# Value projection as three products of halves, and a new order of transpositions around the tokens' one

### Which function is being tuned?

```python
query = hidden_states @ Wq                       # (2, 2048, 640)
keyt, valt = enc @ Wk, enc @ Wv                  # 124 text tokens
hs = _mha(query, keyt, valt)                     # 8 heads of 80
ca_q1 = einsum('btc,th->bch', ca, Wq_ca)[:, indices, :]   # from the 4 last tokens
ca_hs1 = _mha(ca_q1, residual, residual)         # queries over all 2048 rows of x
ca_q2 = ca_hs1 @ Wq
ca_hs2 = _mha(ca_q2, ca @ Wk_ca, ca @ Wv_ca)
out = (hs + ca_hs2) @ Wout + b_out + residual
```

### What was edited?

GpSimd makes high and low halves of the text context, right after the keys' low halves, and of the value weights, between the first and the second normalisation of the text probabilities. `wv_lo` lies where `wv` lay, `wv_hi` behind it over rows of `xT` that have been used by then. Each half of the values is then nine fp32r matmuls of 320 columns in place of three fp32 ones; the whole first half stands ahead of the last `scores`, the whole second half behind it, and ScalarE copies both before any transposed unit. The output weights' halves move later on GpSimd. `probs_T(2)` moves from behind `tokens_T` to ahead of it and into bank 4; `probs_T(3)` moves from the second loop (`LATE[0]`) to right behind `tokens_T`. Behind the loop `probs_T(6)` stands between the last two sums, `probs_T(7)` ahead of the transposition of the sums. VectorE writes the maximum twice, once straight into `as_`, in place of a copy.

```diff
-LATE = {0: 3, 1: 4, 5: 5}
+LATE = {1: 4, 5: 5}
-T_BANK = (5, 1, 5, 4, 5, 5, 1, 2)
+T_BANK = (5, 1, 4, 5, 4, 5, 1, 2)
...
+            def context_halves():
+                pool.wait_ge(wkca_s, 32)
+                nc.gpsimd.tensor_tensor(ctx_hi[:, :, :], ctxT[:, :, 0:NK], one[:, :].unsqueeze(2).broadcast_to([P, CT, NK]), ALU.mult).then_inc(ctxh_made, 1)
+                pool.wait_ge(ctxh_made, 1)
+                nc.gpsimd.tensor_tensor(ctx_lo[:, :, :], ctxT[:, :, 0:NK], ctx_hi[:, :, :].bitcast(F32), ALU.subtract).then_inc(ctxl_made, 1)
+            def value_weights():
+                pool.wait_ge(wv_s, 16)
+                pool.wait_ge(c_ps, 4)
+                for c in range(CT):
+                    nc.gpsimd.tensor_tensor(wv_hi[:, c, :], wv[:, c, :], one[:, :].broadcast_to([P, H]), ALU.mult).then_inc(wvh_made, 1)
+                for c in range(CT):
+                    pool.wait_ge(wvh_made, c + 1)
+                    nc.gpsimd.tensor_tensor(wv_lo[:, c, :], wv[:, c, :], wv_hi[:, c, :].bitcast(F32), ALU.subtract).then_inc(wvl_made, 1)
...
             keys_rest(1)
+            context_halves()
...
             normed(0)
+            value_weights()
+            normed(1)
             wout_hi(0)
             wout_hi(1)
-            normed(1)
-            for j in range(2, KT):
-                wout_hi(j)
             normed(2)
             pool.wait_ge(aTs_made, 1)
             normed(3)
-            for j in range(KT):
+            wout_rest(0)
+            wout_rest(1)
+            for j in range(2, KT):
+                wout_hi(j)
                 wout_rest(j)
... ScalarE
             value_half(0)
+            value_half(1)
             probs_T(0)
...
             probs_T(1)
-            value_half(1)
... VectorE
+            nc.vector.tensor_reduce(as_[:, :, TOP].bitcast(F32R), mpart[:, :, :], AX.X, ALU.max).then_inc(mh_made, 1)
             nc.vector.tensor_reduce(mraw[:, :], mpart[:, :, :], AX.X, ALU.max).then_inc(mraw_made, 1)
-            dve.wait_ge(mraw_made, 1)
-            nc.vector.tensor_copy(as_[:, :, TOP].bitcast(F32R), mraw[:, :]).then_inc(mh_made, 1)
             dve.wait_ge(mh_made, 1)
+            dve.wait_ge(mraw_made, 1)
... TensorE
+            def value_half(f, ws):
+                if ws[0] == 0:
                     pe.wait_ge(*((y_made, PAIRS), (gT_made, PAIRS))[f])
+                    pe.wait_ge(ctxl_made, 1)
+                    pe.wait_ge(wvl_made, CT)
+                for w in ws:
+                    l, r = ((ctx_hi, wv_hi), (ctx_lo, wv_hi), (ctx_hi, wv_lo))[w]
+                    for c in range(CT):
+                        last = mul(PS[0:NK, UNIT_BANK["v", f], 0:HALF], l[:, c, :], r[:, c, f * HALF:(f + 1) * HALF],
+                                   start=(w == 0 and c == 0), stop=(w == 2 and c == CT - 1), skip_group_check=True)
...
-                pe.wait_ge(*((exp_made, 7), (mx_made, PAIRS), (pTa_made, 1), (v_made, 2), (pT_made, 1), (pT_made, 3), (e_made, 14), (e_made, 16))[at])
+                pe.wait_ge(*((exp_made, 7), (mx_made, PAIRS), (v_made, 2), (pTa_made, 1), (pT_made, 1), (pT_made, 2), (e_made, 14), (e_made, 16))[at])
...
-            value_half(0, (0, 1))
+            value_half(0, (0, 1, 2))
             scores(PAIRS - 1)
-            value_half(0, (2,))
-            value_half(1, (0, 1))
+            value_half(1, (0, 1, 2))
             probs_T(0)
             third_rows()
             probs_T(1)
+            probs_T(2)
             pe.wait_ge(ml_made, 1)
             tokens_T(0).then_inc(aTs_ps, 1)
-            probs_T(2)
-            value_half(1, (2,))
+            probs_T(3)
... sums_of
-                    pe.wait_ge(pT_made, 2)
+                    pe.wait_ge(pT_made, 3)
...
             sums_of(TILES - 2)
+            probs_T(6)
             sums_of(TILES - 1)
-            probs_T(6)
+            probs_T(7)
             pe.wait_ge(ns_made, 1)
...
-            probs_T(7)
```

More of the change, by code:

```diff
@@ L109, in build @@
         ctxT = sb("ctxT", [P, CT, P])
+        ctx_hi = sb("ctx_hi", [P, CT, NK], F32R)
+        ctx_lo = sb("ctx_lo", [P, CT, NK], F32R)
         part = sb("part", [P, H])
@@ L195, in build @@
             pass
+        with nc.sbuf_tensor("wv_lo", [P, CT, H], F32R) as wv_lo, nc.sbuf_tensor("wv_hi", [P, CT, H], F32R) as wv_hi:
+            pass
         xT = sb("xT", [P, CHUNKS, KT, CHUNK])
@@ L268, in build @@
         v2r_made, four_made = sem("v2r_made"), sem("four_made")
+        ctxh_made, ctxl_made, wvh_made, wvl_made = sem("ctxh_made"), sem("ctxl_made"), sem("wvh_made"), sem("wvl_made")
         SMALL = 4 * 16
@@ L619, in _ @@
             dve.wait_ge(mx_made, PAIRS)
+            nc.vector.tensor_reduce(as_[:, :, TOP].bitcast(F32R), mpart[:, :, :], AX.X, ALU.max).then_inc(mh_made, 1)
             nc.vector.tensor_reduce(mraw[:, :], mpart[:, :, :], AX.X, ALU.max).then_inc(mraw_made, 1)
+            dve.wait_ge(mh_made, 1)
             dve.wait_ge(mraw_made, 1)
-            nc.vector.tensor_copy(as_[:, :, TOP].bitcast(F32R), mraw[:, :]).then_inc(mh_made, 1)
-            dve.wait_ge(mh_made, 1)
             tt(as_[:, :, TOP + 1].bitcast(F32R), mraw[:, :], as_[:, :, TOP], sub).then_inc(ml_made, 1)
@@ L835, in scores @@
                 last.then_inc(d_ps, 1)
-            def value_half(f, cs):
-                if cs[0] == 0:
+            def value_half(f, ws):
+                if ws[0] == 0:
                     pe.wait_ge(*((y_made, PAIRS), (gT_made, PAIRS))[f])
[L841 to L845, removed]
+                    pe.wait_ge(ctxl_made, 1)
[5 more added lines that the diff above has]
+                                   start=(w == 0 and c == 0), stop=(w == 2 and c == CT - 1), skip_group_check=True)
+                if ws[-1] == 2:
                     last.then_inc(v_ps, 1)
```

### Where does the old version spend its time?

How to read it: one execution, slowest core, us unless ns; L and a number is a source line. 1 busy time by engine, 2 the same in 40 slices (tenths; PEclk the granted TensorE clock), 3 DMA queues, 4 the chain that set the end, 5 groups by cost and what they waited for, 6 DMA issues and landing times.

```text
span 119.8 us, 2774 instructions; the slowest of 8 cores (117.7 to 119.8 us)
## 1 busy us (share of the span) xinstructions
PE 110.4 (92%) x988; PEld 88.4 (74%) x988; DVE 65.1 (54%) x114; ACT 49.1 (41%) x131; POOL 36.3 (30%) x39
## 2 busy tenths in 40 slices
PE   0379999999999999999999989999999999999990
PEld 0347788674999999797899967567784248999990
DVE  0337884011397597787597798489605419202211
ACT  4113401010923666456456468798973036000000
POOL 6000240000003520004108985599900006930000
PEclk9999999999999999999999999999999999999998
DMA  2899999999999880000680000000001950022041
GB/s 61 158 327 306 325 309 319 322 341 349 312 324 338 238 310 10 5 0 0 201 346 5 0 0 0 0 8 0 3 5 31 318 201 5 5 109 96 14 161 58
DMA packets 4701, 17.73 MB, mean 148 GB/s; under 512 B 878, under 2 KB 1646, under 8 KB 3920
## 3 DMA queue, kind: packets, MB, share of 16 engines
q1 hardware_dynamic: 4688, 17.56, 44.6%
HBM read 16.25 MB, written 1.31 MB: 147 GB/s over the span
## 4 chain that ended last, share of the span: by engine, by line
PE 83%; DVE 7%; DMA 4%; issue 2%; SPq 1%; ACT 0%; DVEq 0%; ACTq 0%
PE PS L750 16%; PE PS L1019 15%; PE PS L802 14%; PE PS L887 5%; PE PS L952 5%; DVE mpart L579 5%; PE PS L962 5%; PE PS L939 4%; DMA wq_f<-in_wq 4%; PE PS L901 3%; PE PS L763 3%; PE PS L833 3%; PE PS L728 1%; PE PS L891 1%; PE PS L817 1%
## 5 line engine op out<-in xcount | busy, mean ns | idle before, releaser
L802 PEld LDWEIGHTS PS<-fold,xT 128*128 128x128 f32 x160 | 18.4, 192 | 1.7 <-issue 1.7
L802 PE MATMUL PS<-fold,xT 128*128 128x56 f32 (+1 forms) x160 | 19.2, 276 | 0.0
L579 DVE TENSOR_REDUCE mpart<-PS 98x8 f32<-98x2048 f32 x8 | 18.2, 2274 | 0.2 <-PE PS L833 0.2
L435 ACT ACTIVATE ex<-PS,neg 128x124 f32<-128x124 f32 x32 | 11.3, 366 | 6.6 <-DVE neg L586 6.6
L750 PE MATMUL PS<-x_hi,wq_hi 128*128 128x512 f32 x25 | 8.4, 467 | 5.7 <-ACT wq_hi L376 5.7
L445 ACT ACTIVATE e<-PS 128x784 f32<-128x784 f32 x16 | 11.8, 847 | 0.4 <-PE PS L952 0.3
L350 POOL TENSOR_TENSOR ex<-ex,rinv 128x992 f32<-128x992 f32 x4 | 7.4, 1842 | 15.2 <-DVE rinv L592 12.5
L1019 PE MATMUL PS<-wo_hi,oT_hi 128*128 128x320 f32 x40 | 11.7, 313 | 0.0
L1019 PE MATMUL PS<-wo_hi,oT_lo 128*128 128x320 f32 x40 | 11.6, 311 | 0.0
L1019 PE MATMUL PS<-wo_lo,oT_hi 128*128 128x320 f32 x40 | 11.5, 309 | 0.0
L750 PEld LDWEIGHTS PS<-x_hi,wq_hi 128*128 128x128 f32 x25 | 5.4, 228 | 7.9 <-issue 6.9
(11 more groups left out here) (126 smaller groups left out, 195.1 us busy)
## 6 DMA issues: line engine op xcount, KB each, us to landing
xT<-in_xt SPq DMA_DIRECT2D x3, 1280.0 KB, 19.5
wqT<-in_wqT SPq DMA_DIRECT2D x1, 1600.0 KB, 14.6
wo_f<-in_wout SPq DMA_DIRECT2D x1, 1600.0 KB, 7.5
xT<-in_xt SPq DMA_DIRECT2D x5, 256.0 KB, 6.4
wq_f<-in_wq SPq DMA_DIRECT2D x4, 320.0 KB, 8.0
xres<-in_xres SPq DMA_DIRECT2D x1, 1280.0 KB, 7.3
wkca<-in_wkca SPq DMA_DIRECT2D x1, 960.0 KB, 9.9
wk<-in_wk SPq DMA_DIRECT2D x1, 960.0 KB, 16.4
```

Source lines behind the costliest of these rows:

```text
L435: last = nc.scalar.activation(ex[:, i, h, :], PS[:, UNIT_BANK["b", n], h % R * NK:(h % R + 1) * NK], ACT.Exp, bias=neg[:, i, h:h + 1], sca ...
L579: nc.vector.tensor_reduce(mpart[:, :, d], PS[0:NQ, 0:R, :].rearrange("p r (o n) -> p (r o) n", o=2), AX.X, ALU.max)\
L802: last = mul(PS[:, 6 + g % 2, c0:c0 + len(hs) * GW], xT[:, n, j, at:at + P], fold[:, PIECE_AT[j, hs[0]]:PIECE_AT[j, hs[-1]] + 1, :].rearra ...
```

### What were the times without the change?

| what | value |
|---|---|
| time, median of 3 runs | 121.57 us (121.25 to 121.72) |
| profiled execution: time, span of the slowest core | 121.32 us, 119.8 us |
| busy: TensorE, VectorE, ScalarE, GpSimd | 110.4, 65.1, 49.1, 36.3 us |
| granted TensorE clock, share of full speed | 0.997 to 1.0 on all cores |
| value products, TensorE (line 843) | 12 records of 128x320, 3.8 us; the first starts at 69.57 us |
| VectorE's last partial maximum (line 579) | 71.72 to 74.02 us |
| the tail of the chain: output products, last sum (lines 1019, 692) | 98.91 to 117.01 us, 117.11 to 117.60 us |

### What did the forecast say?

VectorE's last partial maximum, then ScalarE's sixteen exponentials were taken to bound the kernel. Exponentials starting 0.1 to 0.2 us later, with nothing gained inside or behind the loop, summed to plus 0.15 us: 121.7 us, range 121.0 to 122.3.

### Faster or slower?

The edit cost 1.1% of the run time.

The changed kernel took 122.59 us (122.53 to 123.05, 4 runs) against 121.41 us for the kernel before beside it: a ratio of 1.0106, 95% interval 1.0062 to 1.0151. It is slower, and outside the predicted range.

The account below looks back on a forecast made before the run.

Parts of the forecast that it names:

- Inside the loop 0.6 us of TensorE goes away: Second attention's loop: TensorE has 0.6 us less work, but ScalarE idled only 0.34 us there, from a unit that stays.
- Starts near 75.4: Ahead of the second loop: the tokens' transposition starts near 75.4 instead of 75.04 us, behind an extra 0.57 us unit.
- 0.1 to 0.2 us later for the exponentials: Start of the second loop: later spreading, partly offset by two waits now gone, starts the exponentials 0.1 to 0.2 us later.
- 1.4 us for a half of the values: Value products on TensorE: nine matmuls of about 0.15 us each, 1.4 us a half instead of about 1.6 to 1.9.
- GpSimd ready in time: GpSimd's six new operations, at most 1.8 us each, end by 68.5 us, before TensorE asks for them near 69.5.
- No change behind the loop: Behind the second loop: the same matmuls stand in another order, so no change in time.
- The way to slower that was named: Ahead of the loop: the extra unit starts late, delaying the tokens' transposition by a whole microsecond, 122.4 us.
- GpSimd's work moved into the loop: Second loop, experiments' rival: output weights' halves on GpSimd slow it; 122.2 us or more with the wait undone; no chance given.

### Why was the prediction wrong?

The forecast was 121.7 us (121.0 to 122.3), no change; measured were 122.59 us. The main cause of the slowdown is that the change left TensorE too little to do at the start of the second attention's loop, by moving a unit of transpositions (`probs_T(3)`) out of it and by letting the first sums (`sums_of(0)`) wait for the third copy of transposed probabilities instead of the second. The wait by itself cost about 0.4 us. The holes also let TensorE's granted clock fall to its lower level in that loop, on 14 of 32 cores in four runs. On such a core the loop's sixteen exponentials took 14.16 us instead of 12.24 (15.32 on one core), on the one core at full clock in the same execution 12.67. Averaged over the eight cores of the two profiled executions the last sum ended 2.02 us later (118.36 us against 116.34), and the loop was 1.90 us longer (14.12 against 12.22). With four useless transpositions put into the hole no core of 80 lost its clock and the ratio to the kernel before went from 1.0106 to 1.003; with the wait alone taken away (the fifth unit in another bank) the ratio was 1.0002.

One part stays open. In two of the four runs the slowest core kept full clock, and the 18 such cores averaged 119.5 us, about 1.0 us above the cores of the kernel before (118.5 us, in runs taken beside the experiments); the loop accounts for 0.43 us of that, and what makes up the rest is not shown.

Point by point:

- **"Inside the loop 0.6 us of TensorE goes away", worth nothing since ScalarE paces it.** This is the step that failed. That it gains nothing was right: without the wait and at full clock the loop took 12.25 us, before 12.24. But the sum treated TensorE's free time as free. On the slowest core TensorE was busy 2.13 us instead of 2.99 in the loop's first 3.1 us, and in the next 4 us its clock was 0.57; 32 matmuls of the sums took 1.37 us instead of about 0.88, and ScalarE waited 2.05 us for TensorE instead of 0.34. An engine that merely kept pace became the slower one.
- **No term for the first sums' wait.** The diff shows it going from the second copy to the third, since the third unit, now in bank 4, and the fifth share that bank with each other and with the sums. The sum of the prediction did not price it. Put alone into the kernel before, it lengthened the loop from 12.24 to 12.64 us and the time by 0.43% (0.03% to 0.83%).
- **"Starts near 75.4" for the tokens' transposition, 0.1 to 0.2 us later for the exponentials.** The direction of the first was right and its size too large: from the last maximum to the end of the spreading it took 2.15 us instead of 2.04, where 2.43 had been forecast. The two units of transpositions now ahead of it took 1.02 us in the chain, not two times 0.57, and before there had been a short wait behind the one unit that stood there. The exponentials in fact began 2.84 us after the maximum, before 2.89: slightly earlier and not later, as the first scores no longer waited for the value product that had stood behind the tokens (0.15 us after the spreading, before 0.30).
- **1.4 us for a half of the values, and GpSimd ready in time.** Right: the two halves took 1.33 and 1.52 us in the chain. GpSimd ended the value weights at 64.54 us and the first product began at 68.42.
- **No change behind the loop.** Right on average: over the eight cores of the profiled execution the output began 9.60 us after the last exponential, before 9.64. Single cores scatter from 9.4 to 10.2 us, in part by a stop described below.
- **The way to slower that was named, 122.4 us.** Its time was near by chance: it supposed a late start of the extra unit, and there was none. The units began 0.26 us after the maximum (73.19 against 72.93), as before (74.27 against 74.02).

The rival explanation, GpSimd's work moved into the loop, is out: that work was unchanged in the kernel that took 121.3 us with the wait undone.

How the fall comes about was seen only as far as the traces go: the clock fell in kernels with both a hole at the loop's start and another near the first sums or just ahead of the loop, and on changing cores from run to run. One core of the changed kernel kept full clock with the same poor filling (2.12 of 3.10 us) as the one that lost it (2.13). The Trainium skill, "TensorE: Matmul & The Clock Gate", Part 1, says that "the default state is throttled, and activity releases the throttle"; the trace agrees for the core that lost it, with a granted clock of 0.57 in the 4 us after the poorly filled stretch, in which TensorE was busy for 3.81 us, and 1.00 in the next 4 us. The same page of the Trainium skill, in its section "HAM oscillation — how this bites in real kernels", tells of one kernel in which a long gap between bursts brought the clock down. Here no single matmul gap at the loop's start was longer than about 0.7 us, so by measurement several short ones were enough.

### What carries over to other kernels?

TensorE's free time beside a pacing engine was not free here: before moving work out of a loop that another engine paces, read TensorE's busy time in that stretch and look, after the change, at the clock of every core, since the slowest core sets the time. When a unit is moved into another buffer, price every wait of the diff whose count went up, even by one; here one bank shared by two units cost 0.4 us directly and opened one of the holes. Where TensorE has to wait, put work there that is needed anyway, and if the clock falls, test it by adding work.

### What did the runs show of the hardware that was not expected?

That added work made a kernel about 0.9 us faster (ratio 1.0106 to 1.003), and that holes of 0.45, 0.70 and 0.43 us were enough to halve the clock on some cores and not on others in one and the same run.

Also, behind the last scores TensorE stopped in the middle of a row of sums with nothing that the profile shows to wait for. The timelines of core 0 of the changed kernel, and of core 4 of the kernel with four transpositions added:

```profile
88.26 1.55 PE L979 MATMUL PS<-e,ybuf 128*25 128x98 f32 x64
90.05 0.54 PE L979 MATMUL PS<-e,ybuf 128*25 128x98 f32 x16 [0.24 <-issue]
```

```profile
87.41 1.53 PE L979 MATMUL PS<-e,ybuf 128*25 128x98 f32 x60
89.50 0.69 PE L979 MATMUL PS<-e,ybuf 128*25 128x98 f32 x20 [0.56 <-issue]
```

Its length differs from core to core (0 to 0.6 us; six of the eight cores of the changed kernel had none), but its place moved by exactly the four records that were added ahead. With three transpositions left out of the kernel before, it moved the other way by three: the weight loads paused behind 74 of the last 96 records of the sums instead of 71. So it seems to belong to a position in the instruction stream and not to the work. In the changed kernel the two cores that stopped each had a packet of the instruction queue (q8 of the profile) that began 2.6 and 2.7 us before their weight loads went on (87.44 to 90.05 us, 87.64 to 90.37); on the other six it began at least 3.2 us before the place. That points to the loading of instructions, but no run varied it, so the cause is not shown.
